# Final sum of a mixture-of-experts kernel laid over 96 partitions of 31 rows in place of 124 of 24

## The diff under test

The three tables of 2976 rows lie over 96 partitions with 31 consecutive rows each, not over 124 partitions with 24. The four pieces take 8, 8, 8 and 7 of these rows in each partition, where they took 6 each. The bytes, the number of transfers and additions and their order are the same; a full piece is 96 x 1536 values where it was 124 x 1152. The residual and first-half tiles lose their axis of pieces, since the last piece is shorter, and a piece is a slice of rows.

```diff
--- before.py
+++ after.py
@@ -57,8 +57,10 @@
 Y_ROWS = SLOTS + (E + SPARE) * 128
 
 
-LP, CJ = 124, 6
-NP_ = B * S // (LP * CJ)
+LP, CJ = 96, 8
+ROWS_P = B * S // LP
+NP_ = -(-ROWS_P // CJ)
+assert ROWS_P * LP == B * S
 
 ROUTE = 28
 ROUTE_SEL = 17
@@ -322,7 +324,7 @@
         hidT = sb("hidT", [128, 2, FF])
         y_raw = sb("y_raw", [128, 2, D])
         y_row = sb("y_row", [128, 2, D])
-        last_r, last_ya = sb("last_r", [LP, NP_, CJ, D]), sb("last_ya", [LP, NP_, CJ, D])
+        last_r, last_ya = sb("last_r", [LP, ROWS_P, D]), sb("last_ya", [LP, ROWS_P, D])
         last_yb = sb("last_yb", [LP, 2, CJ, D])
         experts_w = sb("experts_w", [128, E, W_COLS])
         moe_scope.close()
@@ -498,6 +500,12 @@
             if not isinstance(value, int):
                 eng.sem_inc(s["apart"], 1)
 
+        def piece(k):
+            return slice(k * CJ, min((k + 1) * CJ, ROWS_P))
+
+        def piece_b(k):
+            return last_yb[:, k % 2, 0:min(CJ, ROWS_P - k * CJ)]
+
         block = ctx.enter_context(nc.Block())
 
 
@@ -585,7 +593,7 @@
                 load_expert(e)
 
             def pieces(a, k):
-                return a.rearrange("(p j) d -> p j d", p=LP)[:, k * CJ:(k + 1) * CJ, :]
+                return a.rearrange("(p j) d -> p j d", p=LP)[:, piece(k), :]
 
             sp.wait_ge(s["scattered"], 16 * TOPK * B)
             for k in range(2):
@@ -609,18 +617,18 @@
                     load_expert(3 + 4 * i + p)
             expert_steps(sp, load_ahead)
             for k in range(NP_):
-                sp.dma_start(last_r[:, k], pieces(r_d, k)).then_inc(s[f"r_loaded{k}"], 16)
+                sp.dma_start(last_r[:, piece(k)], pieces(r_d, k)).then_inc(s[f"r_loaded{k}"], 16)
 
 
             sp.wait_ge(s["y_stored0"], 16 * (NTILE // 2))
             sp.wait_ge(s["y_stored1"], 16 * (NTILE // 2))
             for k in range(NP_):
-                sp.dma_start(last_ya[:, k], pieces(y_d[0:B * S, :], k)).then_inc(s[f"ya_loaded{k}"], 16)
+                sp.dma_start(last_ya[:, piece(k)], pieces(y_d[0:B * S, :], k)).then_inc(s[f"ya_loaded{k}"], 16)
                 at_least(sp, s["last_out"], k - 1)
-                sp.dma_start(last_yb[:, k % 2], pieces(y_d[B * S:SLOTS, :], k)).then_inc(s[f"yb_loaded{k % 2}"], 16)
+                sp.dma_start(piece_b(k), pieces(y_d[B * S:SLOTS, :], k)).then_inc(s[f"yb_loaded{k % 2}"], 16)
             for k in range(NP_):
                 sp.wait_ge(s["last_out"], k + 1)
-                sp.dma_start(pieces(out.rearrange("b s d -> (b s) d"), k), last_ya[:, k]).then_inc(s["out_stored"], 16)
+                sp.dma_start(pieces(out.rearrange("b s d -> (b s) d"), k), last_ya[:, piece(k)]).then_inc(s["out_stored"], 16)
             sp.wait_ge(s["out_stored"], 16 * NP_)
 
 
@@ -1294,10 +1302,10 @@
             for k in range(NP_):
                 dve.wait_ge(s[f"r_loaded{k}"], 16)
                 dve.wait_ge(s[f"ya_loaded{k}"], 16)
-                dve.tensor_tensor(last_ya[:, k], last_ya[:, k], last_r[:, k], ALU.add).then_inc(s["last_chain"], 1)
+                dve.tensor_tensor(last_ya[:, piece(k)], last_ya[:, piece(k)], last_r[:, piece(k)], ALU.add).then_inc(s["last_chain"], 1)
                 dve.wait_ge(s["last_chain"], k + 1)
                 dve.wait_ge(s[f"yb_loaded{k % 2}"], 16 * (k // 2 + 1))
-                dve.tensor_tensor(last_ya[:, k], last_ya[:, k], last_yb[:, k % 2], ALU.add).then_inc(s["last_out"], 1)
+                dve.tensor_tensor(last_ya[:, piece(k)], last_ya[:, piece(k)], piece_b(k), ALU.add).then_inc(s["last_out"], 1)
```

## What the kernel has to compute

```python
x = x + o @ proj_w + proj_b
h2 = _ln(x, ln2_g, ln2_b).reshape(B * S, D)
logits = h2 @ gate_w + gate_b
wts, sel = jax.lax.top_k(logits, TOPK)              # TOPK = 2
wts = jax.nn.softmax(wts.astype(jnp.float32), axis=-1).astype(x.dtype)
...
for e in range(E):                                  # E = 8
    he = jax.nn.gelu(h2 @ w1[e] + b1[e], approximate=False)
    res = res + cw[:, e:e + 1] * (he @ w2[e] + b2[e])
return x + res.reshape(B, S, D)
```

## Where the time went without the edit

| | us |
|---|---|
| time, median of 3 runs | 1374.71 (1373.34 to 1376.85) |
| span of the profiled execution | 1358.6 |
| TensorE busy in the span | 1124.4 (83%) |
| VectorE busy | 757.8 (56%) |
| ScalarE busy | 518.1 (38%) |
| GpSimd busy | 475.8 (35%) |

### Profiler output for the unedited kernel

The page is one execution under the profiler, slowest core; times in us unless marked ns, Lnnn a source line. Parts: engine busy times, 40 slices in busy tenths (PEclk is TensorE's granted clock), DMA queues, the critical chain, the costliest instruction groups (busy, mean ns, idle before and its releaser), DMA issues.

```text
span 1358.6 us, 24107 instructions
## 1 busy us (share of the span) xinstructions
PE 1124.4 (83%) x7685; PEld 1010.1 (74%) x7685; DVE 757.8 (56%) x2073; ACT 518.1 (38%) x1099; POOL 475.8 (35%) x482
## 2 busy tenths in 40 slices
PE   1777999998998998999999998969258999999500
PEld 1656997986986986987987986848158999999500
DVE  4286546657667576565666646674424555555311
ACT  0433555444454454453454444423022333333100
POOL 5460224327337346346336327345311111111100
PEclk9877999998999898896996989976579999999855
DMA  8401000000000000000000000000285111111222
GB/s 179 93 23 49 3 9 1 1 18 18 1 18 19 1 18 18 0 18 18 0 18 18 0 10 18 1 9 18 55 205 144 39 41 41 41 40 39 91 104 101
DMA packets 63200, 52.19 MB, mean 38 GB/s; under 512 B 28879, under 2 KB 57028, under 8 KB 63125
## 3 DMA queue, kind: packets, MB, share of 16 engines
q1 hardware_dynamic: 42259, 35.90, 9.6%
q0 software_dynamic: 11024, 12.83, 3.6%
q10 hardware_dynamic: 9842, 2.57, 1.1%
HBM read 32.69 MB, written 18.48 MB: 38 GB/s over the span
## 4 chain that ended last, share of the span: by engine, by line
PE 40%; issue 17%; POOL 12%; DMA 8%; DVE 3%; ACT 1%; SPq 1%; POOLq 0%; DVEq 0%
PE bank L1557 10%; PE bank L1569 7%; PE bank L1505 5%; POOL score L736 5%; POOL xs_d L746 4%; DMA last_yb<-y_d 3%; PE bank L1525 3%; PE bank L1377 3%; PE bank L1492 3%; PE bank L1423 2%; DMA r_d<-h_keep 2%; PE bank L1414 2%; POOL k2bd L762 2%; DMA y_d<-y_row,xt 2%; PE bank L1528 1%
## 5 line engine op out<-in xcount | busy, mean ns | idle before, releaser
L736 POOL TENSOR_TENSOR score<-score,smax 96x384 f32<-96x384 f32 x192 | 158.2, 827 | 198.4 <-DVE smax L1176 196.7
L1505 PE MATMUL bank<-v,eT 96*96 96x65 f32 (+1 forms) x1536 | 169.4, 251 | 0.0
L1505 PEld LDWEIGHTS bank<-v,eT 96*96 96x96 f32 x1536 | 162.9, 181 | 0.9
L1557 PE MATMUL bank<-xT,w_now 96*128 96x128 f32 (+1 forms) x1296 | 156.0, 277 | 3.2 <-DVE w_now L478 1.8
L1557 PEld LDWEIGHTS bank<-xT,w_now 96*128 96x128 f32 (+1 forms) x1296 | 154.2, 193 | 3.9 <-DVE xT L1267 3.9
L923 ACT COPY eT<-bank 96x384 f32<-96x384 f32 x192 | 91.0, 474 | 169.0 <-PE bank L1492 166.8
L796 POOL DMA_INDIRECT y_d<-y_row,xt x54 | 51.7, 957 | 240.7 <-DVE y_row L1290 240.7
L1492 PEld LDWEIGHTS bank<-ident,score 96*96 96x96 f32 x768 | 82.5, 135 | 69.9 <-ACT score L927 47.4
L1492 PE MATMUL bank<-ident,score 96*96 96x96 f32 x768 | 105.6, 264 | 25.8 <-ACT score L927 25.5
L1569 PE MATMUL bank<-w_now,hidT 128*128 128x192 f32 x648 | 115.5, 329 | 0.0
L927 ACT ACTIVATE score<-score 96x384 f32<-96x384 f32 x192 | 100.2, 522 | 26.8 <-POOL score L736 26.5
(11 more groups left out here) (239 smaller groups left out, 2121.4 us busy)
## 6 DMA issues: line engine op xcount, KB each, us to landing
experts_w<-in_L_ffn_w SPq DMA_DIRECT2D x16, 576.0 KB
xt<-xs_d SPq DMA_DIRECT2D x54, 97.0 KB, 1.9
r_d<-h_keep SPq DMA_DIRECT2D x8, 279.0 KB
last_r<-r_d SPq DMA_DIRECT2D x4, 558.0 KB
last_ya<-y_d SPq DMA_DIRECT2D x4, 558.0 KB
last_yb<-y_d SPq DMA_DIRECT2D x4, 558.0 KB
out<-last_ya SPq DMA_DIRECT2D x4, 558.0 KB
txt_d<-txt_h SPq DMA_DIRECT2D x22, 84.0 KB, 1.7
```

The costliest lines, as they stand in the source:

```text
L736: pool.tensor_tensor(score[:, at], score[:, at], smax[:, at].unsqueeze(2).broadcast_to([SL, UH, SL]), ALU.subtract).then_inc(s["shifted"], 1)
L1505: ins = pe.matmul(z_bank[k % 2][0:SL, h * w:(h + 1) * w], eT[:, k % 2, h * SL:(h + 1) * SL], v[:, g, u * UH + h, :], start=True, stop=True)
L1557: ins = pe.matmul(banks[2 + h][:, j * 128:(j + 1) * 128], w1_now[0:HALF + c, p % 2, c, first:first + 128], xT[0:HALF + c, p % 2, c, :], st ...
```

## A guess before measuring

Behind the last expert tile it took transfers alone as the bound: a tail of 24 to 30 us against 74.5, starting about 3 us earlier. Sum: about 50 us off, 1325 us, range 1316 to 1338.

## Measured

Change in run time: -4.0%.

| | before | after |
|---|---|---|
| median time, us | 1374.03 (1365.29 to 1376.85, 4 runs) | 1316.47 (1305.67 to 1328.78, 4 runs) |
| ratio after to before | | 0.9602, 95% interval 0.9537 to 0.9667 |
| span of the profiled execution, us | 1358.6 | 1313.0 |

The change makes the kernel about 4% faster. Each median here is over all runs, but the ratios are worked out from the fast runs alone, since executions of a kernel fall into a fast and a slower state, so a ratio differs a little from the quotient of two medians (0.958 here).

A forecast was written before the change was run, and what follows sets the result against it.

The forecast's parts named there:

- The mechanism that it named: Final transfers: each goes to as many engines as divide its partitions evenly, about 4 of 16 for 124, all 16 for 96.
- strongest way to slower: Final transfers: rate follows the partition count, 105 GB/s becomes 81, tail grows about 21 us, 1396 us; chance of slower 0.03.
- The tail's length: From first table load to the span's end: 24 to 30 us against 74.5, so 44 to 50 us saved.
- one rate of 260 GB/s for all bytes: Final transfers: the expert loads' 218 GB/s at share 0.84, filled up to 260, gives 26 us.
- the landing of the first pair: Start of the table loads: the first pair of pieces lands after about 4 us.
- eight additions of 1.8 us: Final sum: eight additions grow from 1.36 us to about 1.8, about 14 us in sequence.
- The start of the tail: Before the first table load: residual loads no longer run into the last result stores, so the tail starts about 3 us earlier.
- a rest of the residual pass: After the first table load: leftover residual bytes pass along with the 6.86 MB of tables and output; no separate time given.

The follow-up runs named there:

- a second series: The changed kernel run once more, unedited, against the kernel before: 1315.42 us against 1372.55 us, ratio 0.9568.

## Looking back

### Why the prediction was right

The prediction was 1325 us with a range of 1316 to 1338; measured were 1316.47, inside, but only 0.5 us above its low end. The mechanism that it named is the one that the runs show, and its saving of about 50 us is what the tail lost.

**The main cause.** The final sum is bound by transfers, and the number of DMA engines of a transfer was set by the divisors of its partitions. 124 partitions used 4 engines (busy share 0.26, 105 GB/s), 96 use 16 (share 1.0, 248 GB/s in the loads, 420 to 430 in the stores). From the last expert tile's bias addition to the end the kernel took 81.3 us and takes 30.4: 50.9 us less. This was shown from both sides. With 93 partitions and the same 6144 bytes per partition of a transfer the share was 0.19, three engines, and the tail 110.6 us. With the old 124 partitions and every transfer cut into 112 and 12 partitions the tail was 29.5 us. The prediction's strongest way to slower had been a rate that follows the number of partitions (81 GB/s for 96). The 248 GB/s that 96 partitions reached refute it, and so do the 249 of the cut transfers with 124. The 93 partitions alone would not have done so: their 78 GB/s are also 105 x 93/124.

The Trainium skill says this in "DMA: Bandwidth & Descriptors", section "Why a DMA increments its semaphore by 16 and not by 1": the number of engines is the largest up to 16 that divides the slowest dimension on both sides. The three shares agree: 0.26, 1.0 and 0.19 for 124, 96 and 93. The same page of the Trainium skill, under "Rules for kernel authors", advises against two transfers over disjoint halves of the partitions, as both halves go over the same 16 engines. Here the uncut transfer had only 4 of them, and the measurement decides for a cut: into 112 and 12 partitions it took 51.7 us off the tail.

**The tail's length.** The prediction put 24 to 30 us between the first table load and the end; it was 26.2. In part that is luck, for its terms were off both ways and it never said how they combine. It took one rate of 260 GB/s for all bytes, from the weight loads, which gave 26 us; the table loads got 248, so the 4.57 MB of tables need 18.4 us, and the stores about 425, so 2.29 MB need 5.4 us. Together these are 24 us. The other 2 us pass before the first bytes move and while the last store lands. It put 4 us to the landing of the first pair; the first piece took 4.9 and its partner from the second table 6.9. It named eight additions of 1.8 us, 14 us, as a term beside the bytes. They took 1.75 and 1.55 us, and all eight ran while transfers kept the engines busy (share 0.93 or more), so they added next to nothing.

**The start of the tail.** The prediction saw it 3 us earlier, since the residual load would no longer run into the last result stores. From the last bias addition to the first table load there were 6.74 us before and 4.25 after, 2.5 us less. The reason was half right: the residual load, now on all 16 engines, hits the result stores harder while it lasts (one took 8.2 us to land where the median had been 5.5, and VectorE waited 0.4 and 0.9 us for such landings), but it is over when the last store goes out, and that one lands in 2.3 us.

**A term that was not priced by itself.** Only "a rest of the residual pass" was said of the load that stood before the tables on the same four engines. With it alone over 16 engines the tail lost 7.9 us: 2.4 ahead of the first table load, the gain that the prediction had put at 3, and 5.5 behind it, for which it had no price. With the output stores alone over 16 engines 16.4 us went. The table loads have the remainder: with all transfers of the old layout over 16 engines 51.7 us went, so 51.7 - 7.9 - 16.4 = 27.4 us are theirs, if the three add up.

**Why the time lies at the low end.** 50.9 us off the tail are a ratio of 0.963; the runs gave 0.960, and 0.957 in a second series, with intervals of 0.954 to 0.967 and 0.947 to 0.967. The medians are 57.6 us apart. The few us beyond 50.9 are within the scatter of both kernels (1354 to 1389 us for the kernel before in that second series). They can't be told from a small gain ahead of the tail, of which the traces show nothing: ahead of the tail the changed kernel took 1282.6 and 1282.7 us, the kernel before 1277.3. The sum does not contain them, so that the time lies this near the low end of the range, and still inside, is not its doing.

### What to carry to other kernels

Look at the DMA share together with the GB/s wherever a kernel waits for transfers: a steady 0.26 or 0.19 in a stretch that only moved bytes was 4 or 3 of 16 engines here, and the partition count of the transfer had a poor divisor. Pick a count that 16 divides, even if it is the smaller one (96 rather than 124), or leave the layout and cut each transfer into a part with a count that 16 divides and a rest. A load issued early on few engines need not be hidden; here it stood in front of what the same engines carried next, and cost 5.5 us.

### What the runs showed of the hardware

- Four or three engines carry 26 GB/s each in loads from device memory; 11 carry 15.4 to 16.5, and 16 carry 15.5 (17 in the second trace of the changed kernel). In stores 16 engines keep 26 each. The packets of the traces say the same: one of 6144 bytes took 236 ns in a table load on 3 engines, 396 on 11, 400 on 16, and 234 in a store on 3 or 16 (medians). Four times the engines gave 2.4 times the load rate and 4 times the store rate. Why an engine gets less in loads when more engines take part was not found out, nor whether it is their number or the fewer partitions for each.
- 16 engines full of residual loads stretched the landing of an indirect store of GpSimd from 2.3 us to 8.2, and to 9.0 and 10.1 in two further traces of kernels with these residual loads, though it is issued from another queue.
